# Layer 1's attention scores: one four-byte product per block, or three single-pass products of high and low parts

## The chip, the cores and the metric

The kernel runs on one core of a Trainium2 chip. TensorE (PE in the rows; its weight loads are PEld) multiplies, VectorE (DVE), ScalarE (ACT) and GpSimd (POOL) do the element work, SyncE (SP) issues transfers. The metric is the device time of one execution in microseconds (us), as the median of several runs.

## The reference, cut to what matters

The program is two transformer layers over 4 sequences of 256 rows by 256 columns. Each layer has a cross-attention part and a feed-forward part with its own causal attention and a mixture of 8 experts. What the change touches is the causal attention of layer 1, with 32 query heads and 8 key heads of 64 columns:

```
q = (h @ wq).reshape(b, s, NH, D).transpose(0, 2, 1, 3)     # NH 32, D 64
k = (h @ wk).reshape(b, s, NKV, D).transpose(0, 2, 1, 3)    # NKV 8
k = jnp.repeat(k, GROUPS, axis=1)
scores = jnp.einsum('bhqd,bhkd->bhqk', q, k) / jnp.sqrt(jnp.float32(D))
scores = jnp.where(causal, scores, jnp.finfo(scores.dtype).min)
attn = jax.nn.softmax(scores, axis=-1)
```

## The kernel before

The attention of a layer is written by `front_phase`, once for layer 0 (heads of 128 columns) and once for layer 1 (heads of 64). It is a software pipeline over units: a unit is two heads of one sequence, so layer 1 has 16 units to a sequence and 64 in all. Every engine runs its own in-order program, a loop over u, with semaphores between the engines. I call one turn of that loop an iteration.

TensorE in iteration u does `scores(u)` (line 460), projects the queries of unit u+2 and, in some iterations, a pair of keys, a block of values or a turned block of rows (line 426 for queries and keys), then transposes the probabilities of unit u-2 (line 469), multiplies them with the values for unit u-3 (lines 490 and 491) and projects the output of unit u-4 (line 507).

VectorE in iteration u takes the low part of the output of unit u-4 (line 967), takes the row maxima of the scores of unit u (line 955, four pieces, each with a read of its accumulator), inverts the sums of unit u-1 (line 963), copies the queries of unit u+2 out of PSUM (line 937), and, when there are keys in this iteration, copies them (line 941). A key job is a pair of key heads, and each of the two heads goes into both halves of the 128 rows of `kT`, hence four copies of 64 rows. GpSimd divides the exponentials by their sums (line 736).

There are 16 key jobs in layer 1: for the first sequence one ahead of the loop and one in each of iterations 2, 3 and 4, and for each later sequence c one in each of the four iterations 16(c-1)+7 to 16(c-1)+10.

All projections, turned rows and small routing products share two PSUM banks, `psQ`, through `Ring`: jobs get numbers in the order of the program, and even and odd numbers alternate between the banks. A job may start when VectorE or ScalarE has released the bank of the job two numbers ahead of it (`enter` waits for `q_free`). In an iteration with keys the ring has one query job and one key job, so each key job takes the bank of the key job before it.

Projections and the output product already work with high and low parts: a number is rounded to the format `F32R` (the high part), the rest is the low part, and `TERMS` lists the three products high-high, high-low and low-high that are added up. The scores of both layers are plain four-byte products (`F32`). In layer 1 the two heads of a unit lie in rows 0 to 63 and rows 64 to 127 of `qT`, and each head's scores are two products: 128 query rows by 128 keys, and 128 query rows by 256 keys (`PARTS`).

Of the kernel before, what the change touches and what calls it, by code (L numbers as in the profile page):

```python
# [14 lines left out]
F32 = mybir.dt.float32  # L15
# [3 lines left out]
F32R = mybir.dt.float32r  # L19
ALU = mybir.AluOpType  # L20
# [3 lines left out]
P = 128  # L24
NB, S, D = 4, 256, 256
# [168 lines left out]
def front_phase(nc, g, sem, scratch, lay):  # L194
# [3 lines left out]
    tag, hd, U, KU = f"a{lay.n}", lay.hd, lay.units, lay.kunits  # L198
    G = NB * U
    group = lay.heads // lay.kv  # L200
    HB = 2 * hd // P
    W = 3 * P
    TERMS = ((0, 0), (0, 1), (1, 0))
    PARTS = [(0, P, C_MASK + P), (P, 2 * P, C_MASK)]
    ring = Ring(lay)
# [5 lines left out]
    coef = scratch(f"{tag}_coef", [P, 12, TS])  # L211
    yb = [[scratch(f"{tag}_yb{i}_{h}", [P, KB, S], F32R) for h in range(2)] for i in range(2)]
    oT = [[scratch(f"{tag}_oT{i}_{h}", [P, HB * S], F32R) for h in range(2)] for i in range(3)]
    kT = [scratch(f"{tag}_kT{i}", [P, lay.kv, S]) for i in range(2)]
    v = [scratch(f"{tag}_v{i}", [P, TS, KW]) for i in range(2)]
    qT = [scratch(f"{tag}_qT{i}", [P, HB, S]) for i in range(3)]
    rot = [scratch(f"{tag}_rot{i}", [P, 2, S]) for i in range(2)] if lay.rope else None
    pr = [scratch(f"{tag}_p{i}", [P, 2, W]) for i in range(3)]
    prT = [scratch(f"{tag}_pT{i}", [P, 2, W]) for i in range(2)]
# [83 lines left out]
    q_free = [sem(f"{tag}_q_free{i}") for i in range(2)]  # L303
    taken = sem(f"{tag}_taken")
    roped = sem(f"{tag}_roped") if lay.rope else None
    s_mm = sem(f"{tag}_s_mm")
# [12 lines left out]
    psQ, psS, psT, psO, psW = [bank[0], bank[7]], bank[1:3], bank[3:5], bank[5], bank[6]  # L319
# [4 lines left out]
    def ready(*job):  # L324
        if lay.rope:
            return roped, ring.take(*job) + 1
        return q_free[ring.bank(*job)], ring.uses(*job) + 1

    with nc.Block() as block:
# [21 lines left out]
        def _(pe):  # L351
# [93 lines left out]
            def scores(u):  # L445
                pe.wait_ge(*ready("Q", u))
                if u % U % group == 0:
                    pe.wait_ge(*ready("K", u // U, u % U // group))
                for i in range(2):
                    if u >= 1:  # L450
                        pe.wait_ge(s_rd, 4 * u - 2 + 2 * i)
                    kv = (2 * (u % U) + i) // group
                    keysT = kT[u // U % 2]
                    for r, (c0, n, _) in enumerate(PARTS):
                        if hd == P:
                            lhs, rhs = qT[u % 3][:, i, r * P:(r + 1) * P], keysT[:, kv, 0:n]
                        else:
                            half = slice(i * hd, (i + 1) * hd)
                            lhs, rhs = qT[u % 3][half, 0, r * P:(r + 1) * P], keysT[half, kv, 0:n]
                        mm = nc.tensor.matmul(psS[i][:, c0:c0 + n], lhs, rhs, start=True, stop=True)  # L460
                    mm.then_inc(s_mm, 1)

            def turn(u):
                pe.wait_ge(p_ok, 2 * (u + 1))
                for i in range(2):
                    if u >= 1:
                        pe.wait_ge(t_sb, 2 * u - 1 + i)
                    for j in range(3):
                        mm = nc.tensor.transpose(psT[i][:, j * P:(j + 1) * P], pr[u % 3][:, i, j * P:(j + 1) * P], ident)  # L469
                    mm.then_inc(t_mm, 1)  # L470
# [335 lines left out]
        def _(dve):  # L806
# [113 lines left out]
            def take(*job):  # L920
                j = ring.bank(*job)
                dve.wait_ge(q_full[j], ring.uses(*job) + 1)
                if job[0] == "Q" and job[1] >= 3:
                    dve.wait_ge(s_mm, 2 * (job[1] - 2))
                if job[0] == "K" and job[1] >= 2:
                    dve.wait_ge(s_mm, 2 * U * (job[1] - 1))
                if lay.rope:
                    m, h = ring.take(*job), P // 2
                    ps = psQ[j][:].rearrange("p (i s) -> p i s", i=2)
                    if m >= 2:  # L930
                        dve.wait_ge(roped, m - 1)
                    nc.vector.tensor_tensor(dest(job), ps, cos.to_broadcast([P, 2, S]), ALU.mult).then_inc(taken, 1)
                    nc.vector.tensor_tensor(rot[m % 2][0:h], ps[h:P], sin[h:P].to_broadcast([h, 2, S]), ALU.mult).then_inc(taken, 1)
                    nc.vector.tensor_tensor(rot[m % 2][h:P], ps[0:h], sin[0:h].to_broadcast([h, 2, S]),
                                            ALU.mult).then_inc(q_free[j], 1)
                elif job[0] == "Q":
                    nc.vector.tensor_copy(qT[job[1] % 3][:, 0, :], psQ[j][:, 0:S]).then_inc(q_free[j], 1)
                else:
                    for i in range(2):
                        for half in range(2):  # L940
                            cp = nc.vector.tensor_copy(kT[job[1] % 2][half * hd:(half + 1) * hd, 2 * job[2] + i, :],
                                                       psQ[j][i * hd:(i + 1) * hd, 0:S])
                    cp.then_inc(q_free[j], 1)

            def maxima(u):
                for i in range(2):
# [120 lines left out]
            features(0)  # L1067
            take("K", 0, 0)
            take("Q", 0)
            take("Q", 1)  # L1070
            if lay.n == 0:
# [807 lines left out]
```

## Time and profile before

| | |
|---|---|
| median of 3 runs | 1271.79 us (1271.34 to 1273.53) |
| profiled execution, own time | 1273.4 us |
| its span, first to last instruction | 1271.6 us |
| TensorE busy in the span | 1094.5 us (86%) |
| VectorE busy | 698.2 us (55%) |
| ScalarE, GpSimd busy | 626.2 us (49%), 413.7 us (33%) |
| TensorE's mean granted clock | 0.938 |

The profiled execution is one run and lies 1.6 us above the median, with 1.8 us around its span. Busy shares are means over phases with different limits. Layer 1's attention stands at about 655 to 965 us of the span.

### The profile page before, as it was taken

To read this page: it belongs to the slowest core of one execution; us is meant where nothing else is said; L and a number is where in the kernel's file an instruction comes from. 1 tells how busy PE (TensorE), PEld (TensorE's weight loads), DVE (VectorE), ACT (ScalarE), POOL (GpSimd) and SP (SyncE) were. 2 spreads that over 40 slices of the span, in tenths; PEclk is the share of its full clock that TensorE was granted. 3 is DMA by queue.
4 is the path that set the end of the run, shared out by engine and by line. 5 is a ranking of instruction groups with operands and counts; after the bars stand their busy time and mean duration, and the time that the engine had idled before them with its cause. 6 is when DMAs were issued, how large, how long until landed. Compare 5 with 4: busy or idle time off the path is not lost. (4 is left out here: it accounts for less than half of the span.)

```text
span 1271.6 us, 21703 instructions
## 1 busy us (share of the span) xinstructions
PE 1094.5 (86%) x6440; PEld 758.3 (60%) x6440; DVE 698.2 (55%) x2496; ACT 626.2 (49%) x1797; POOL 413.7 (33%) x600
## 2 busy tenths in 40 slices
PE   3669899898399992888968999999995899999994
PEld 2559788796266560333436778777774566656652
DVE  5898978674224545799745547455553123332333
ACT  6235545555244331777966676676773332222221
POOL 3275545543200232434208344344443100000132
PEclk9989999999599995698979999999998899999998
DMA  9980000004281218000000000000014524040013
GB/s 316 286 224 2 1 18 1 18 12 204 67 309 52 100 67 315 4 1 2 1 1 1 1 2 19 2 6 13 2 43 190 169 127 197 2 199 1 17 46 133
DMA packets 38640, 100.77 MB, mean 79 GB/s; under 512 B 3008, under 2 KB 31488, under 8 KB 35840
## 3 DMA queue, kind: packets, MB, share of 16 engines
q1 hardware_dynamic: 34784, 89.13, 20.1%
q0 software_dynamic: 3744, 10.24, 2.3%
q8 instruction: 58, 0.95, 0.3%
q14 instruction: 54, 0.44, 0.1%
HBM read 67.03 MB, written 32.33 MB: 78 GB/s over the span
## 5 line engine op out<-in xcount | busy, mean ns | idle before, releaser
L1245 PE MATMUL bank<-ring,e_xsT 128*128 x552 | 264.1, 601 | 0.7 <-ACT e_xsT L1286 0.4
L587 ACT ACTIVATE a_p<-a_p,a_nmax 128x128 f32<-128x128 f32 (+1 forms) x384 | 170.1, 444 | 167.1 <-DVE a_nmax L955 166.7
L736 POOL TENSOR_TENSOR a_p<-a_p,a_rinv 128x256 f32<-128x256 f32 x192 | 154.7, 827 | 234.4 <-DVE a_rinv L963 234.0
L1319 DVE TENSOR_TENSOR e_hid<-e_up,bank 128x256 f32<-128x256 f32 x138 | 58.0, 420 | 239.4 <-ACT e_up L1293 181.1
L1293 ACT ACTIVATE e_up<-bank 128x256 f32<-128x256 f32 x138 | 52.9, 383 | 268.4 <-PE bank L1245 268.2
L1219 POOL DMA_INDIRECT ys<-rows,e_home x46 | 44.2, 960 | 362.7 <-issue 208.9
L1245 PEld LDWEIGHTS bank<-ring,e_xsT 128*128 128x128 f32 x552 | 105.3, 193 | 77.2 <-issue 70.5
L955 DVE CUSTOM_DVE_ANT_0 a_p<-bank,con 128x128 f32<-128x128 f32 (+1 forms) x384 | 115.7, 352 | 49.0 <-issue 48.5
L1264 PE MATMUL bank<-ring,e_hidT 128*128 x552 | 141.8, 380 | 0.0
L426 PE MATMUL bank<-a_yb,whi_qkv 128*128 128x256 f32 x640 | 135.6, 308 | 6.8 <-DVE a_yb L915 4.2
L426 PEld LDWEIGHTS bank<-a_yb,whi_qkv 128*128 128x128 f32 x640 | 103.8, 196 | 31.2 <-issue 23.3
L967 DVE TENSOR_TENSOR a_oT<-bank,a_oT 128x256 fp32r<-128x256 f32 (+1 forms) x96 | 49.1, 511 | 121.0 <-ACT a_oT L627 120.8
L460 PE MATMUL bank<-a_kT,a_qT 64*128 64x256 f32 (+3 forms) x768 | 109.2, 347 | 3.2 <-POOL a_qT L743 2.1
L507 PE MATMUL bank<-whi_o,a_oT 128*128 128x256 f32 x512 | 109.4, 309 | 0.0
L1264 PEld LDWEIGHTS bank<-ring,e_hidT 128*128 128x128 f32 x552 | 94.2, 190 | 7.2
L595 ACT ACTIVATE a_pT<-bank 128x384 f32<-128x384 f32 x192 | 82.0, 476 | 28.9 <-PE bank L469 28.4
L426 PE MATMUL bank<-a_yb,wlo 128*128 128x256 f32 x320 | 92.0, 288 | 0.0
L1539 DVE TENSOR_REDUCE x_nmax<-bank 128x2 f32<-128x512 f32 x128 | 81.6, 682 | 17.7 <-PE bank L1684 15.7
L507 PEld LDWEIGHTS bank<-whi_o,a_oT 128*128 128x128 f32 x512 | 81.8, 192 | 13.5 <-issue 11.1
L469 PE MATMUL bank<-con,a_p 128*128 128x128 f32 x576 | 82.0, 280 | 6.4 <-POOL a_p L736 5.7
L460 PEld LDWEIGHTS bank<-a_kT,a_qT 64*128 64x128 f32 (+1 forms) x768 | 71.7, 191 | 15.0 <-issue 3.0
L1625 ACT ACTIVATE x_pT<-bank 128x512 f32<-128x512 f32 x128 | 70.8, 608 | 18.0 <-PE bank L1696 17.8
(209 smaller groups left out, 1934.7 us busy)
## 6 DMA issues: line engine op xcount, KB each, us to landing
ring<-wm SPq DMA_DIRECT2D x6, 6144.0 KB, 17.9
xs<-g_zero SPq DMA_DIRECT2D x2, 9252.0 KB, 63.9
wraw<-wa SPq DMA_DIRECT2D x10, 1024.0 KB, 13.3
rows<-xs SPq DMA_DIRECT2D x46, 128.5 KB, 2.0
k_rep<-ctx_rep SPq DMA_DIRECT2D x4, 1024.0 KB, 5.9
keys<-k_part SPq DMA_DIRECT2D x4, 512.0 KB, 2.6
x_keys<-keys SPq DMA_DIRECT2D x4, 512.0 KB, 5.7
x_planes<-ys SPq DMA_DIRECT2D x8, 256.0 KB, 7.7
```

The costliest lines, as they stand in the source:

```text
L426: mm = nc.tensor.matmul(ps[:, i * S:(i + 1) * S], weights(wp, at, P), yb[b % 2][xp][:, k, :], start=(k == 0 and wp + xp == 0), stop=(k == ...
L460: mm = nc.tensor.matmul(psS[i][:, c0:c0 + n], lhs, rhs, start=True, stop=True)
L469: mm = nc.tensor.transpose(psT[i][:, j * P:(j + 1) * P], pr[u % 3][:, i, j * P:(j + 1) * P], ident)
L507: mm = nc.tensor.matmul(psW[:, t * D:(t + 1) * D], oT[u % 3][xp][:, i * S + t * P:i * S + (t + 1) * P], weights(wp, WO0 + c * D, D), start ...
L587: nc.scalar.activation(p, p, ACT.Exp, scale=-1.0, bias=nmax[u % 3][:, k:k + 1], accum_out=total[u % 3][:, k:k + 1]).then_inc(expd, 1)
L595: nc.scalar.activation(prT[u % 2][:, i, :], psT[i][:, 0:W], ACT.Copy).then_inc(t_sb, 1)
L736: nc.gpsimd.tensor_tensor(p, p, r[:, :, k:k + 1].to_broadcast([P, 2, n]), ALU.mult).then_inc(p_ok, 1)
L955: nc.vector.tensor_tensor_reduce(pr[u % 3][:, i, c0:c0 + n], psS[i][:, c0:c0 + n], con[:, m:m + n], -lay.scale, 3.0e38, ALU.add, ALU.min, ...
L1245: mm = nc.tensor.matmul(psH[s % 2][:], xsT[:, t, k, :], ring[:, bass.ds(w, 2 * CF)], start=(k == 0), stop=(k == KB - 1))
L1264: mm = nc.tensor.matmul(psD[s % 2][:, 0:D], hidT[s % 2][:, k, :], ring[:, bass.ds(w, D)], start=(k == 0), stop=(k == FB - 1))
L1539: nc.vector.tensor_reduce(nmax[u % 2][:, t].rearrange("p (h e) -> p h e", e=2)[:, :, e], psS[e][:].rearrange("p (h s) -> p h s", h=2), AX_ ...
L1625: nc.scalar.activation(pT[u % 4][:, q // 2, q % 2], psP[q % 2][:], ACT.Exp, scale=float(1.0 / np.sqrt(np.float32(XD)))).then_inc(expd, 1)
```

## The change

In layer 1 (`parted`, where the layer has no rotary step) the copies of queries and keys out of PSUM write the high part in `F32R`, VectorE then subtracts that high part from PSUM into a second tensor (`qTl`, `kTl`), and `scores` adds three products of parts for each block, with the heads alternating. The subtractions wait for the copies through a new semaphore, `high_in`. The bank is released after the last subtraction. Layer 0 is as it was.

```diff
-    kT = [scratch(f"{tag}_kT{i}", [P, lay.kv, S]) for i in range(2)]
+    parted = not lay.rope
+    FR = F32R if parted else F32
+    kT = [scratch(f"{tag}_kT{i}", [P, lay.kv, S], FR) for i in range(2)]
+    qT = [scratch(f"{tag}_qT{i}", [P, HB, S], FR) for i in range(3)]
+    if parted:
+        kTl = [scratch(f"{tag}_kTl{i}", [P, lay.kv, S], F32R) for i in range(2)]
+        qTl = [scratch(f"{tag}_qTl{i}", [P, HB, S], F32R) for i in range(3)]
+        high_in = sem(f"{tag}_high_in")
...
+                    if parted:
+                        continue
                     for r, (c0, n, _) in enumerate(PARTS):
...
+                if not parted:
+                    return
+                keysT = (kT[u // U % 2], kTl[u // U % 2])
+                query = (qT[u % 3], qTl[u % 3])
+                for r, (c0, n, _) in enumerate(PARTS):
+                    for kp, qp in TERMS:
+                        for i in range(2):
+                            kv, half = (2 * (u % U) + i) // group, slice(i * hd, (i + 1) * hd)
+                            mm = nc.tensor.matmul(psS[i][:, c0:c0 + n], query[qp][half, 0, r * P:(r + 1) * P], keysT[kp][half, kv, 0:n],
+                                                  start=(kp + qp == 0), stop=(kp == 1))
+                            if r == 1 and kp == 1:
+                                mm.then_inc(s_mm, 1)
...
                 elif job[0] == "Q":
-                    nc.vector.tensor_copy(qT[job[1] % 3][:, 0, :], psQ[j][:, 0:S]).then_inc(q_free[j], 1)
+                    i, m = job[1] % 3, ring.take(*job)
+                    nc.vector.tensor_copy(qT[i][:, 0, :], psQ[j][:, 0:S]).then_inc(high_in, 1)
+                    dve.wait_ge(high_in, m + 1)
+                    nc.vector.tensor_tensor(qTl[i][:, 0, :], psQ[j][:, 0:S], qT[i][:, 0, :].bitcast(F32), ALU.subtract).then_inc(q_free[j], 1)
                 else:
...
+                    c, m = job[1] % 2, ring.take(*job)
+                    parts = [(i, slice(half * hd, (half + 1) * hd), psQ[j][i * hd:(i + 1) * hd, 0:S]) for i in range(2) for half in range(2)]
+                    for i, half, ps in parts:
+                        cp = nc.vector.tensor_copy(kT[c][half, 2 * job[2] + i, :], ps)
+                    cp.then_inc(high_in, 1)
+                    dve.wait_ge(high_in, m + 1)
+                    for i, half, ps in parts:
+                        lo = nc.vector.tensor_tensor(kTl[c][half, 2 * job[2] + i, :], ps, kT[c][half, 2 * job[2] + i, :].bitcast(F32),
+                                                     ALU.subtract)
+                    lo.then_inc(q_free[j], 1)
```

The scores of one unit in TensorE's program, before: head 0 writes bank 1, head 1 bank 2; `kT` and `qT` are the turned keys and queries.

```order
L460 MATMUL bank1<-a1_kT1,a1_qT2 128x128
L460 MATMUL bank1<-a1_kT1,a1_qT2 128x256
L460 MATMUL bank2<-a1_kT1,a1_qT2 128x128
L460 MATMUL bank2<-a1_kT1,a1_qT2 128x256
```

The same unit in the changed program; `qTl` and `kTl` are the low parts.

```order
L474 MATMUL bank1<-a1_kT1,a1_qT2 128x128
L474 MATMUL bank2<-a1_kT1,a1_qT2 128x128
L474 MATMUL bank1<-a1_kT1,a1_qTl2 128x128
L474 MATMUL bank2<-a1_kT1,a1_qTl2 128x128
L474 MATMUL bank1<-a1_kTl1,a1_qT2 128x128
L474 MATMUL bank2<-a1_kTl1,a1_qT2 128x128
L474 MATMUL bank1<-a1_kT1,a1_qT2 128x256
L474 MATMUL bank2<-a1_kT1,a1_qT2 128x256
L474 MATMUL bank1<-a1_kT1,a1_qTl2 128x256
L474 MATMUL bank2<-a1_kT1,a1_qTl2 128x256
L474 MATMUL bank1<-a1_kTl1,a1_qT2 128x256
L474 MATMUL bank2<-a1_kTl1,a1_qT2 128x256
```

Four instructions became twelve, and the second head no longer stands behind both products of the first.

An iteration with keys on VectorE, before, from the end of the maxima to the first work of the next iteration; the output part (`oT`) there is the one for which TensorE's value and output products wait.

```order
L963 RECIPROCAL a1_rinv0<-a1_sum0 128x4
L937 COPY a1_qT0<-bank7 128x256
L941 COPY a1_kT1<-bank0 64x256 x4
L967 TENSOR_TENSOR a1_oT1_1<-bank5,a1_oT1_0 128x256
```

The same place in the changed program.

```order
L987 RECIPROCAL a1_rinv0<-a1_sum0 128x4
L954 CAST a1_qT0<-bank7 128x256
L956 TENSOR_TENSOR a1_qTl0<-bank7,a1_qT0 128x256
L961 CAST a1_kT1<-bank0 64x256 x4
L965 TENSOR_TENSOR a1_kTl1<-bank0,a1_kT1 64x256 x4
L991 TENSOR_TENSOR a1_oT1_1<-bank5,a1_oT1_0 128x256
```

One subtraction follows the copy of the queries and four follow the copies of the keys, all ahead of the next output part.

## Rows read from the trace of the kernel before

**Rows 1.** The page: span, and busy time of each engine.

```profile
span 1271.6 us, 21703 instructions
PE 1094.5 (86%) x6440; PEld 758.3 (60%) x6440; DVE 698.2 (55%) x2496; ACT 626.2 (49%) x1797; POOL 413.7 (33%) x600
```

**Rows 2.** Windows: start of layer 1, three key iterations, plain iterations; busy us, clock.

```profile
655.00:661.00 6.00, 5.46 (x26) 4.75 (x26) 2.54 (x6) 3.97 (x3) 0.00 (x0) 0.50 0.00 0
776.46:791.02 14.56, 14.56 (x121) 11.76 (x121) 11.14 (x52) 9.00 (x33) 8.83 (x10) 1.00 0.12 38
800.00:835.00 35.00, 35.00 (x291) 27.05 (x288) 16.89 (x107) 23.94 (x90) 15.21 (x26) 1.00 0.01 1
```

**Rows 3.** Timeline: one key iteration and the next one's start (start us, us taken).

```profile
781.31 0.93 PE L460 MATMUL bank<-a_kT,a_qT 64*128 64x128 f32 x8
782.18 0.51 PE L426 MATMUL bank<-a_yb,whi_qkv 128*128 128x256 f32 x2
782.28 0.28 DVE L955 CUSTOM_DVE_ANT_0 a_p<-bank,con 128x128 f32<-128x128 f32 x1 [0.90 <-issue]
783.49 0.39 DVE L937 COPY a_qT<-bank 128x256 f32<-128x256 f32 x1
783.59 0.28 PE L426 MATMUL bank<-a_yb,wlo 128*128 128x256 f32 x1
783.71 0.82 PE L469 MATMUL bank<-con,a_p 128*128 128x128 f32 x6
783.91 1.73 DVE L941 COPY a_kT<-bank 64x256 f32<-64x256 f32 x4
...
785.81 0.42 DVE L967 TENSOR_TENSOR a_oT<-bank,a_oT 128x256 fp32r<-128x256 f32 x1 [0.17 <-ACT a_oT L627]
...
786.17 0.93 PE L460 MATMUL bank<-a_kT,a_qT 64*128 64x128 f32 x8
...
787.85 0.40 PE L426 MATMUL bank<-a_yb,whi_qkv 128*128 128x256 f32 x2
```

**Rows 4.** Groups by line and shape, 700 to 960 us: busy us, mean ns.

```profile
L469 PE MATMUL bank<-con,a_p 128*128 128x128 f32 x336 | 46.8, 276 | 0.9 <-POOL a_p L736 0.9
L460 PE MATMUL bank<-a_kT,a_qT 64*128 64x256 f32 x224 | 34.0, 377 | 0.0
L967 DVE TENSOR_TENSOR a_oT<-bank,a_oT 128x256 fp32r<-128x256 f32 x55 | 23.3, 424 | 77.3 <-ACT a_oT L627 77.3
```

**Rows 5.** Timeline of TensorE, narrow windows inside the scores of one unit.

```profile
786.17 0.39 PE L460 MATMUL bank<-a_kT,a_qT 64*128 64x128 f32 x2
786.17 0.50 PE L460 MATMUL bank<-a_kT,a_qT 64*128 64x128 f32 x4
786.49 0.61 PE L460 MATMUL bank<-a_kT,a_qT 64*128 64x256 f32 x4
```

**Rows 6.** Timeline of TensorE, the scores of one unit of layer 0.

```profile
205.11 1.48 PE L460 MATMUL bank<-a_kT,a_qT 128*128 128x128 f32 x8
```

**Rows 7.** Timeline of TensorE in the cross-attention part: two-byte transposes of 128 columns.

```profile
559.94 0.62 PE L1653 MATMUL bank<-x_ident,x_xq 128*128 128x128 bf16 x8
```

**Rows 8.** Timeline of VectorE and TensorE ahead of the loop of layer 1.

```profile
656.51 1.73 DVE L941 COPY a_kT<-bank 64x256 f32<-64x256 f32 x4 [1.76 <-PE bank L426]
658.30 0.79 PE L426 MATMUL bank<-a_yb,whi_qkv 128*128 128x256 f32 x2 [0.54 <-DVE a_kT L941]
659.87 1.66 PE L460 MATMUL bank<-a_kT,a_qT 64*128 64x128 f32 x8
```

**Rows 9.** Timeline, the first key iterations: VectorE, GpSimd, TensorE.

```profile
670.06 1.73 DVE L941 COPY a_kT<-bank 64x256 f32<-64x256 f32 x4
...
672.74 3.17 POOL L736 TENSOR_TENSOR a_p<-a_p,a_rinv 128x256 f32<-128x256 f32 x4
...
685.49 0.63 PE L413 MATMUL bank<-con,a_xr 128*128 128x128 f32 x4 [2.79 <-ACT a_xr L559]
```

**Rows 10.** TensorE's waits from 655 to 965 us: total, times, longest.

```profile
PE bank L362 <- DVE a_qT L937: 4.5, 2, 2.3
```

More of the change, by code:

```diff
@@ L213, in front_phase @@
     oT = [[scratch(f"{tag}_oT{i}_{h}", [P, HB * S], F32R) for h in range(2)] for i in range(3)]
-    kT = [scratch(f"{tag}_kT{i}", [P, lay.kv, S]) for i in range(2)]
+    parted = not lay.rope
[6 more added lines that the diff above has]
+        high_in = sem(f"{tag}_high_in")
     v = [scratch(f"{tag}_v{i}", [P, TS, KW]) for i in range(2)]
-    qT = [scratch(f"{tag}_qT{i}", [P, HB, S]) for i in range(3)]
     rot = [scratch(f"{tag}_rot{i}", [P, 2, S]) for i in range(2)] if lay.rope else None
@@ L453, in scores @@
                     keysT = kT[u // U % 2]
+                    if parted:
+                        continue
                     for r, (c0, n, _) in enumerate(PARTS):
[L455 to L460, printed above, removed]
-                    mm.then_inc(s_mm, 1)
+                        mm = nc.tensor.matmul(psS[i][:, c0:c0 + n], qT[u % 3][:, i, r * P:(r + 1) * P], keysT[:, kv, 0:n],
+                                              start=True, stop=True)
+                    mm.then_inc(s_mm, 1)
+                if not parted:
[10 more added lines that the diff above has]
+                                mm.then_inc(s_mm, 1)
             def turn(u):
@@ L936, in take @@
                 elif job[0] == "Q":
-                    nc.vector.tensor_copy(qT[job[1] % 3][:, 0, :], psQ[j][:, 0:S]).then_inc(q_free[j], 1)
-                else:
[L939 to L943, printed above, removed]
+                    i, m = job[1] % 3, ring.take(*job)
+                    nc.vector.tensor_copy(qT[i][:, 0, :], psQ[j][:, 0:S]).then_inc(high_in, 1)
+                    dve.wait_ge(high_in, m + 1)
+                    nc.vector.tensor_tensor(qTl[i][:, 0, :], psQ[j][:, 0:S], qT[i][:, 0, :].bitcast(F32), ALU.subtract).then_inc(q_free[j], 1)
+                else:
+                    c, m = job[1] % 2, ring.take(*job)
[8 more added lines that the diff above has]
+                    lo.then_inc(q_free[j], 1)
             def maxima(u):
```

## The prediction

> **What bounds the kernel now.** I read the page first, then windows over layer 1's attention, then the timeline of one iteration. On the page TensorE is busy 86% of the span and VectorE 55% [rows 1], so TensorE is the likely bound, but a mean says nothing about the stage that changes. The windows do [rows 2]. Over 35 us of plain iterations TensorE is busy for all 35.00 us and VectorE for 16.89. Over three iterations with key jobs TensorE is again busy throughout (14.56 of 14.56 us), and VectorE for 11.14, or 3.7 us of each 4.85. So this stage goes at TensorE's pace, and what the change saves or costs on TensorE counts in full. VectorE has room in a plain iteration, and about 1.1 us of it in an iteration with keys. The reader should keep that second number: the change hands VectorE five subtractions there.
>
> **TensorE: what the scores cost now.** One unit's scores take 0.86 us, from their start to the first projection after them (781.31 to 782.18) [rows 3]. Eight matmul records stand for four instructions, so each four-byte product runs as two passes. Are the two heads side by side already? The narrow windows say yes [rows 5]: two matmuls of 128 columns begin within 0.02 us, and all four of that shape have begun before any of 256, although in the program head 0's product of 256 keys stands ahead of everything of head 1. Layer 0 gives the same answer from outside [rows 6]: its same eight passes, on all 128 rows and so one after the other, need 1.48 - 0.38 = 1.10 us from the first start to the last (0.38 is the mean of the last one [rows 4]), against 0.93 - 0.38 = 0.55 in layer 1. Half the time: the halves of the rows overlap now. Alternating the heads in the program can't gain that again.
>
> Here a rule of the Trainium skill speaks for the change. Its page "TensorE: Matmul & The Clock Gate", Part 3, "What overlaps and what doesn't", has matmuls starting strictly in program order; by it head 1 would now begin behind head 0's wide product, and alternating would be worth up to 1.10 - 0.55 = 0.55 us a unit. The narrow windows disagree, with head 1 starting 0.01 to 0.02 us behind head 0.
>
> A pass of 256 columns follows the one before at (0.61 - 0.38) = 0.23 less the 0.01 between the heads, 0.22 us [rows 4, 5]; a pass of 128 columns at (0.50 - 0.39) = 0.11 [rows 5]. Per half the passes are 2 x 0.11 + 2 x 0.22 = 0.66, and 0.20 of the 0.86 is for the ends of the block.
>
> **TensorE: what they will cost.** Each half gets six steps, three of 128 columns and three of 256. A single pass of 256 columns in the high and low format has a row: a pair of line 426 takes 0.40 and a single record 0.28, so one follows the other at 0.12 us [rows 3]. A step of 128 columns in that format, with 64 rows, isn't in the trace. Nearest are the four-byte transposes, one pass, 128 columns, a new weight each: six in 0.82, so (0.82 - 0.276) / 5 = 0.11 [rows 3, 4]. The passes of 128 columns in the present scores stand at the same 0.11, so I read it as the floor that loading 128 four-byte weight columns sets. Below it stand the two-byte transposes, (0.62 - 0.22) / 7 = 0.06 [rows 7] (0.22 is about the length of one of them); above it the two passes that a 128-column product takes now, 2 x 0.11 = 0.22. I take 0.11, the row that is nearest in bytes and columns. The block is then 3 x 0.11 + 3 x 0.12 + 0.20 = 0.89 us, 0.03 more than now. I call this difference s. Its ends are 3 x 0.06 + 0.36 + 0.20 = 0.74, s = -0.12, and 3 x 0.22 + 0.36 + 0.20 = 1.22, s = +0.36. TensorE pays 64 s over the units: +1.9 us for 0.03.
>
> A second rule speaks for the change. The Trainium skill's page "FP8 and Floating Point Precision", section "TensorE Precision Notes", has true four-byte products as four passes through the array; three single passes would be three quarters of the 0.66, and the block 0.70 us instead of 0.89. The trace shows two records per product, a wide one nearly twice a wide single pass (0.22 to 0.12), a narrow one no longer than a transpose (0.11 to 0.11), so the saving is there for the wide ones only.
>
> **VectorE: what is added.** The subtraction has its own row: PSUM less a high part into the high and low format, 256 columns, is line 967, 0.424 us [rows 4]. The four copies of keys on 64 rows take 1.73, 0.43 each [rows 3], and I charge a subtraction on 64 rows 0.424 too. The new wait between a copy and its subtraction has no row; it lies between nothing and the 0.17 us for which line 967 sits when it is released by ScalarE [rows 3]. I take 0.05, since nothing crosses to another engine. So queries cost +0.47 in each iteration, and keys +4 x 0.424 + 0.05 = +1.75 in 16 places. Behind them on VectorE wait the next output part and the next maxima, and on TensorE the next job in the same bank.
>
> A plain iteration has room: an iteration is 4.14 us (4.86 less six key steps of 0.12), of which 16.89 / 35.00 or 2.0 us is busy, and 0.47 more changes nothing that TensorE waits for.
>
> An iteration with keys does not. Now the copies of keys end at 783.91 + 1.73 = 785.64, and the next key projection, which needs that bank, starts its matmuls at 787.85, its weights 0.12 earlier [rows 3]. That is 2.09 of slack, and the release moves by 0.47 + 1.75 = 2.22: 0.13 late. VectorE's whole chain in such an iteration becomes 0.42 (line 967) + 1.21 (782.28 to 783.49, maxima and inverse) + 0.42 (783.49 to 783.91, queries) + 0.47 + 1.73 + 1.75 = 6.00 us, against TensorE's 786.17 - 781.31 = 4.86 plus s [rows 3]. From the second key job on VectorE starts the next iteration late and sets the pace, and TensorE loses 1.14 - s at each of the third and fourth key projections and at the value job that next takes that bank. One batch of four costs 0.13 - s + 3 x (1.14 - s) = 3.4 us for s = 0.03. There are three batches, 10.3 us. In two of them a small routing product (ranks) has its bank freed 0.47 later and its follow-up on VectorE delays the keys; I add 0.3 each, 0.6.
>
> **The start of layer 1.** Here the queries of unit 1 wait for the bank of the first keys (0.54 idle, released by line 941) [rows 8], so the +1.75 shows in full. The granted clock is 0.50 there, that is 1.2 GHz [rows 2], and the matmuls of the first block take 1.66 instead of 0.93 [rows 3, 8]. With the columns that dear, streaming three quarters of them gives back a quarter, 0.4. Net +1.35.
>
> **The first batch of keys** (iterations 2 to 4) is mostly covered. Its first copies run 670.06 to 671.79 [rows 9]; with 2.22 more, VectorE reaches the maxima and inverse of iteration 3 some 2.1 later. GpSimd divides two units from 672.74 [rows 9], and the second half of that row needs this inverse: it would start near 675.3 instead of 674.3, 1.0 late. GpSimd's chain then runs through a weight split to the row that ends TensorE's 2.79 us idle time at 685.49 [rows 9]. TensorE's own lateness is hidden in that idle time, so +1.0.
>
> **Turned outputs.** Twice TensorE waits 4.5 us in all for the copy of queries before it may turn a finished output (line 362 behind line 937) [rows 10]. Each grows by 0.47: +0.9.
>
> **The sum.** 1.9 + 10.3 + 0.6 + 1.35 + 1.0 + 0.9 = 16.0 us; as a formula, 52 s + 14.5 (64 s, less the 12 s that the three batches absorb). On the profiled 1273.4 that is 1289.4; the median lies 1.6 below that execution, so I forecast **1288 us**. Nothing later absorbs it: the experts' first weights are fetched after the last query projection, which shifts too.
>
> **Rivals.** (a) *The narrow products run no faster than their two passes do now.* s = 0.36, VectorE has less to add to (TensorE 5.22 per key iteration): the formula gives 33, or 1305. For it: no narrow single pass of this format is in the trace. Against: wide ones stream 256 columns in 0.12.
>
> (b) *No floor under the narrow steps, so that only streamed columns count.* The block is 0.74 by the two-byte steps, or three quarters of 0.66, plus 0.20, 0.70. s = -0.12 to -0.16: 8.3 to 6.2 us, 1278 to 1280. For it: the wide steps do scale so. Against: every four-byte 128-column step in the trace stands at 0.11. This is also what the skill's four passes would give.
>
> (c) *Faster.* The formula turns at s = -0.28, a block of 0.58 us. That takes both narrow steps of 0.06 and the 0.20 of the ends gone, because projections and scores now share one format: 3 x 0.06 + 0.36 = 0.54, s = -0.32, 2 us faster, 1270. Against: line 469, a plain four-byte product, follows line 426 in the usual 0.12 (783.59 to 783.71) [rows 3], so format alone makes no gap; the gap goes with the 64-row shape, which stays.
>
> (d) *VectorE's lateness stays hidden in the batches* (the bank isn't what TensorE next needs): only 1.9 + 1.35 + 1.0 + 0.9 remain, 5 us, 1277. Against: the bank order is fixed, and the slack of 2.09 is measured.
>
> **How the numbers follow.** Forecast as costed, 1284 to 1293 (the new wait at 0.17 adds some 3): 0.56. (a) 0.14. (b) 0.10. (c) 0.08. (d) 0.07. Between these and no change: 0.05. The range 1277 to 1305 leaves out (c), no change, and the far tail of (a). The measurement tells changes of about 0.2%, 2.5 us. (c) lies just there; I count 0.07 of it as faster and the rest as the same: faster 0.07, same 0.06, slower 0.87.
>
> **What would show it.** In the profile after: scores of a unit at 0.89 us to the next projection, with pairs of heads still starting together; subtractions of 0.42; in the iterations that follow a key job, TensorE idle before the key or value projection, released by the subtraction of keys (line 965), near 1.1 us each after the first; plain iterations at 4.14 to 4.17. A block at 1.2 proves (a), at 0.7 (b). If no wait on line 965 shows, the VectorE chain is wrong.

## The result, and the profile after

The change makes the kernel slower: 1291.2 us (median of 4 runs, 1289.78 to 1294.21) against 1272.66 (4 runs, 1271.34 to 1274.24) measured with it, ratio 1.0148, 95% interval 1.0125 to 1.0172. That is 18.5 us; the forecast was 16.

The page of the profiled execution of the changed kernel gives busy times that answer to [rows 1]. That execution took 1294.2 us, the slowest of the four and 3.0 over their median.

```profile
span 1292.4 us, 22358 instructions
PE 1103.9 (85%) x6696; PEld 775.9 (60%) x6696; DVE 748.8 (58%) x2624; ACT 624.8 (48%) x1797; POOL 413.8 (32%) x600
```

VectorE has 50.6 us more to do, TensorE 9.4, and the span grew by 20.8: over half of the loss is time in which TensorE is not busy. The windows that answer to [rows 2] show where: three pieces of the start of layer 1, two key iterations, four plain iterations, and the end of one late iteration.

```profile
657.00:663.00 6.00, 3.24 (x13) 2.98 (x14) 4.09 (x10) 4.58 (x3) 0.00 (x0) 0.50 0.00 0
663.00:669.00 6.00, 6.00 (x29) 5.16 (x29) 3.38 (x16) 1.86 (x8) 0.00 (x0) 0.50 0.00 0
669.00:675.00 6.00, 6.00 (x47) 4.54 (x46) 2.94 (x22) 3.60 (x13) 2.63 (x3) 0.93 0.02 4
711.64:723.30 11.66, 10.26 (x89) 8.37 (x88) 11.30 (x45) 5.75 (x23) 3.21 (x5) 1.00 0.01 1
747.88:764.49 16.61, 16.61 (x153) 13.67 (x153) 9.96 (x58) 11.51 (x45) 6.62 (x9) 1.00 0.01 2
953.00:957.02 4.02, 4.02 (x20) 2.86 (x20) 0.43 (x1) 1.36 (x3) 1.46 (x2) 0.58 0.02 4
```

In plain iterations TensorE is still busy throughout, with VectorE at 9.96 of 16.61 us. In the two key iterations the roles are exchanged: VectorE is busy for 11.30 of 11.66 us and TensorE idles for 1.40. One such iteration, with the row that opens the next one's scores, answers to [rows 3]:

```profile
716.50 1.72 DVE L961 CAST a_kT<-bank 64x256 fp32r<-64x256 f32 x4
717.47 0.33 PE L474 MATMUL bank<-a_kT,a_qT 64*128 64x128 f32 x2
717.64 0.27 PE L474 MATMUL bank<-a_kT,a_qTl 64*128 64x128 f32 x2
717.75 0.28 PE L474 MATMUL bank<-a_kTl,a_qT 64*128 64x128 f32 x2
717.86 0.33 PE L474 MATMUL bank<-a_kT,a_qT 64*128 64x256 f32 x2
718.03 0.28 PE L474 MATMUL bank<-a_kT,a_qTl 64*128 64x256 f32 x2
718.15 0.28 PE L474 MATMUL bank<-a_kTl,a_qT 64*128 64x256 f32 x2
718.25 1.73 DVE L965 TENSOR_TENSOR a_kTl<-bank,a_kT 64x256 fp32r<-64x256 f32 x4
718.35 0.51 PE L432 MATMUL bank<-a_yb,whi_qkv 128*128 128x256 f32 x2
720.01 0.42 DVE L991 TENSOR_TENSOR a_oT<-bank,a_oT 128x256 fp32r<-128x256 f32 x1
720.03 0.50 PE L432 MATMUL bank<-a_yb,whi_qkv 128*128 128x256 f32 x2 [0.70 <-DVE a_kTl L965]
723.30 0.33 PE L474 MATMUL bank<-a_kT,a_qT 64*128 64x128 f32 x2
```

The block of scores runs from 717.47 to the projection at 718.35, 0.88 us; before it was 0.86. The heads start in pairs (x2 in each row). The key projection at 720.03 waits for the last subtraction of the key job before it, which ends at 719.98. The iteration lasts 723.30 - 717.47 = 5.83 us, against 4.86 before.

The waits of TensorE over layer 1 (655 to 990 us: total, times, longest) answer to [rows 10]:

```profile
PE bank L432 <- DVE a_kTl L965: 7.2, 7, 2.3
PE bank L368 <- DVE a_qTl L956: 5.5, 2, 2.8
PE bank L485 <- POOL a_p L752: 3.6, 4, 1.4
PE bank L446 <- DVE a_kTl L965: 2.1, 3, 0.7
PE bank L386 <- DVE a_qTl L956: 1.1, 2, 0.5
```

**Where the time went.** From the timelines I took the first weight load of each unit's scores, so the length of every iteration, and subtracted the same iteration of the kernel before. The runs are told of in the next section. Plain is the mean over 23 iterations without other jobs; the other columns are what is left after taking this mean off each of their iterations. Numbers are us against the kernel before; every trace is one execution.

| run | plain | it. 0 | 1 to 6 (first batch) | 7 to 14 | 21 | 23 to 30 | 37 | 39 to 46 | 57 |
|---|---|---|---|---|---|---|---|---|---|
| changed kernel | 0.020 | 1.26 | 1.18 | 2.95 | 0.43 | 3.02 | 0.49 | 3.02 | 2.06 |
| scores alone | 0.020 | -1.24 | 0.11 | 0.03 | -0.04 | 0.05 | 0.00 | 0.03 | -0.03 |
| low parts alone | 0.000 | 0.74 | 1.05 | 2.99 | 0.48 | 3.08 | 0.56 | 3.07 | 0.54 |
| no key subtractions | 0.020 | -1.24 | 0.08 | 0.03 | 0.43 | 0.50 | -1.15 | 0.49 | 0.50 |
| heads one after the other | 0.300 | 1.26 | -0.10 | 1.58 | -0.39 | 1.63 | -1.86 | 1.63 | -0.32 |
| part by part | 0.027 | 1.27 | 1.19 | 2.93 | 0.42 | 2.98 | 0.42 | 2.99 | 2.04 |
| key jobs spread | 0.035 | 1.26 | 2.08 | 1.43 | 1.85 | 1.41 | 0.48 | 1.29 | 0.50 |
| three key copies | 0.020 | 1.27 | 1.41 | 0.03 | 0.45 | 1.22 | -1.14 | 1.11 | 0.51 |
| both | 0.020 | 0.29 | 1.21 | 0.03 | 1.59 | 0.51 | 0.43 | 0.48 | 0.50 |

For the changed kernel: 63 x 0.020 = 1.3 for the block, 2.95 + 3.02 + 3.02 = 9.0 for the key batches, 1.2 for the first batch, 0.9 for iterations 21 and 37, 2.1 for iteration 57, 1.3 for iteration 0. Ahead of the loop another 1.76 comes in, in the rows that answer to [rows 8]:

```profile
659.12 1.73 DVE L961 CAST a_kT<-bank 64x256 fp32r<-64x256 f32 x4 [1.76 <-PE bank L432]
660.88 1.73 DVE L965 TENSOR_TENSOR a_kTl<-bank,a_kT 64x256 fp32r<-64x256 f32 x4
662.66 0.80 PE L432 MATMUL bank<-a_yb,whi_qkv 128*128 128x256 f32 x2 [2.30 <-DVE a_kTl L965]
664.24 0.47 PE L474 MATMUL bank<-a_kT,a_qT 64*128 64x128 f32 x2
```

TensorE's wait there is 2.30 us instead of 0.54. In all 17.5 us are lost from the first projection to the last scores of layer 1. The remaining 3.3 us of the span's 20.8 lie outside it: layer 1's first projection starts 2.6 us later, after phases that are the same in both programs, and what follows takes 0.7 longer.

### The profile page after: what moved, and what is told of

Read it like the earlier page. It is cut to its first block and busy times, and to the rows that moved or that the text cites. A ratio compares the mean times of both kernels' runs of the same rounds, so it can differ in the third digit from the quotient of the medians.

```text
span 1292.4 us, 22358 instructions
## 1 busy us (share of the span) xinstructions
PE 1103.9 (85%) x6696; PEld 775.9 (60%) x6696; DVE 748.8 (58%) x2624; ACT 624.8 (48%) x1797; POOL 413.8 (32%) x600
## 5 line engine op out<-in xcount | busy, mean ns | idle before, releaser
L485 PEld LDWEIGHTS bank<-con,a_p 128*128 128x128 f32 x576 | 69.1, 147 | 10.0 <-POOL a_p L752 7.4
L523 PE MATMUL bank<-wlo,a_oT 128*128 128x256 f32 x256 | 72.1, 282 | 0.0
```

Source lines behind the costliest of these rows:

```text
L523: mm = nc.tensor.matmul(psW[:, t * D:(t + 1) * D], oT[u % 3][xp][:, i * S + t * P:i * S + (t + 1) * P], weights(wp, WO0 + c * D, D), start ...
```

## The experiments

Each was measured beside runs of the kernel before; that kernel's median was 1270.9 us for the first four below, 1272.3 for the three "part by part", "the kernel before, alternated" and "narrow products plain", and 1272.0 for the other four. Ratios are to the kernel before, and where a difference in us stands beside a ratio it is worked out from the ratio, which is not exactly that of the medians.

**Scores alone.** Does the block by itself cost what the sum says?

```diff
-                keysT = (kT[u // U % 2], kTl[u // U % 2])
-                query = (qT[u % 3], qTl[u % 3])
+                keysT = (kT[u // U % 2], kT[u // U % 2])
+                query = (qT[u % 3], qT[u % 3])
...
-                    for i, half, ps in parts:
-                        lo = nc.vector.tensor_tensor(kTl[c][half, 2 * job[2] + i, :], ps, ...
...
```

> Three products and alternating heads as in the changed kernel, but no subtraction on VectorE: the low parts are left out, and the products read the high part in their place. My theory (TensorE's block is 0.03 us dearer, all else is VectorE's doing): the kernel before plus 64 x 0.03 = 1.9 us, 1274.6 us, block 0.89 us, no wait for the key bank. Rival (the block is what slows the kernel): 1285 us or more. Rival (three single passes are cheaper than two double ones): below 1271 us.

Measured 1274.14 us, ratio 1.0018 (1.0001 to 1.0036): 2.3 us over the kernel before, with 0.1 to 4.6 in the interval. Plain iterations are 0.020 longer, no other column of the table is longer by more than 0.11, and of waits on keys only the 0.5 us at the start is left that the kernel before has too. The twelve products alone cost almost nothing and gain nothing.

**Low parts alone.** VectorE does all of the new work, TensorE the old scores.

```diff
-                for r, (c0, n, _) in enumerate(PARTS):
-                    for kp, qp in TERMS:
...
+                for i in range(2):
+                    kv, half = (2 * (u % U) + i) // group, slice(i * hd, (i + 1) * hd)
+                    for r, (c0, n, _) in enumerate(PARTS):
+                        mm = nc.tensor.matmul(psS[i][:, c0:c0 + n], qT[u % 3][half, 0, r * P:(r + 1) * P].bitcast(F32),
+                                              kT[u // U % 2][half, kv, 0:n].bitcast(F32), start=True, stop=True)
...
```

> All copies and subtractions of the changed kernel on VectorE, but the scores are the two four-byte products per head of the kernel before, read from the high parts; the low parts are left out of the scores. My theory: the key batches lose 0.1 + 3 x 1.0 us each, the start 1.8 us and a late clock, so 1289 us, about 2 us below the changed kernel, block 0.86 us. Rival (the block is the cause): 1273 us, as before.

Measured 1287.91, ratio 1.0131 (1.0107 to 1.0154), 16.7 us over the kernel before, with TensorE's waits as in the changed kernel:

```profile
PE bank L432 <- DVE a_kTl L961: 7.4, 7, 2.3
PE bank L368 <- DVE a_qTl L952: 5.6, 2, 2.9
```

The two halves, 2.3 and 16.7, add up to 19.0, as near to the 18.5 of the whole as the intervals can tell.

**No key subtractions.** The changed kernel without the keys' low parts, the queries' kept; the third product reads the high keys.

```diff
-                keysT = (kT[u // U % 2], kTl[u // U % 2])
+                keysT = (kT[u // U % 2], kT[u // U % 2])
...
-                    dve.wait_ge(high_in, m + 1)
+                    dve.wait_ge(high_in, job[1] + 1)
...
-                    cp.then_inc(high_in, 1)
-                    dve.wait_ge(high_in, m + 1)
-                    for i, half, ps in parts:
-                        lo = nc.vector.tensor_tensor(kTl[c][half, 2 * job[2] + i, :], ps, kT[c][half, 2 * job[2] + i, :].bitcast(F32),
-                                                     ALU.subtract)
-                    lo.then_inc(q_free[j], 1)
+                    cp.then_inc(q_free[j], 1)
```

> As the changed kernel, but the four subtractions of keys are left out, and the third product reads the high keys in place of the low ones; the queries keep theirs. My theory (the bank of the keys, held for the subtractions, is the place): the three batches' 9.3 us, the 1.8 us at the start and the late clock behind it (1.3 us) go; what stays is the block (1.9 us) and the bank of the queries at two turned outputs (0.9 us): 1276 us, and no wait for the key bank over 0.1 us. Rival (VectorE's load as a whole, 64 query subtractions of 0.47 us): 1285 us.

Measured 1274.37, ratio 1.0031 (1.0014 to 1.0047), 3.9 us. The queries' 64 subtractions show in the table at iterations 21, 23, 39 and 57, 0.43 to 0.50 each; the 64 of the keys carry almost all of the rest.

**Heads one after the other.** The prediction said that alternating the heads can't gain, since they overlap in any order. This issues the same twelve products, head 0's six first.

```diff
-                for r, (c0, n, _) in enumerate(PARTS):
-                    for kp, qp in TERMS:
-                        for i in range(2):
+                for i in range(2):
+                    for r, (c0, n, _) in enumerate(PARTS):
+                        for kp, qp in TERMS:
```

> The twelve products of a unit stand head after head again, nothing else differs from the changed kernel. My theory (the halves of the rows overlap whatever the order in the program): the block from the first score matmul to the next projection stays at 0.89 us, the time at that of the changed kernel, 1291 us, within 2 us. Rival (alternating is what makes the heads overlap): the heads follow one another, the block grows by about 0.69 us, and 64 units less the part that the key batches absorb give 52 x 0.69 = 36 us, 1327 us.

Measured 1299.87, ratio 1.0213 (1.0186 to 1.024): neither. The timeline of one unit, in a narrow window and behind it the end of the block:

```profile
827.71 0.33 PE L474 MATMUL bank<-a_kT,a_qT 64*128 64x128 f32 x1
827.87 0.27 PE L474 MATMUL bank<-a_kT,a_qTl 64*128 64x128 f32 x1
827.98 0.28 PE L474 MATMUL bank<-a_kTl,a_qT 64*128 64x128 f32 x1
827.99 0.32 PE L474 MATMUL bank<-a_kT,a_qT 64*128 64x128 f32 x1
...
828.87 0.39 PE L432 MATMUL bank<-a_yb,whi_qkv 128*128 128x256 f32 x1
```

Head 1's first product starts 0.28 us behind head 0's, together with head 0's third and ahead of its three wide ones. So the heads overlap, but late, and the block takes 1.16 us. With twelve instructions to a unit the order does matter. The stalls behind VectorE shrink at the same time (7 to 14: 1.58 instead of 2.95), because a slower TensorE waits less.

**Part by part.** How far ahead of its turn can the other head start?

```diff
-                    for kp, qp in TERMS:
-                        for i in range(2):
+                    for i in range(2):
+                        for kp, qp in TERMS:
```

> The changed kernel with the heads alternating every three products (head 0's three narrow ones, head 1's three narrow ones, then the wide ones likewise) instead of every product. Theory (TensorE can start an instruction of the other half a few places ahead of its turn, so that three products of head 0 ahead are covered and six are not): block 0.89 to 0.95, time 1291 to 1295. Rival (any block of one head's products ahead makes the other head trail, as much as six did): block about 1.17, time 1298 to 1300.

Measured 1292.05, ratio 1.0159 (1.0131 to 1.0187), like the changed kernel. The block, from its first row to the projection:

```profile
826.06 0.34 PE L474 MATMUL bank<-a_kT,a_qT 64*128 64x128 f32 x2
...
826.95 0.51 PE L432 MATMUL bank<-a_yb,whi_qkv 128*128 128x256 f32 x2
```

0.89 us, and both heads' first products begin together although two of head 0's stand between them in the program. Three products ahead are covered, six are not.

**The kernel before, alternated.** The prediction's statement itself, on the four-byte products.

```diff
+                if hd < P:
...
+                    for r, (c0, n, _) in enumerate(PARTS):
+                        for i in range(2):
+                            kv, half = (2 * (u % U) + i) // group, slice(i * hd, (i + 1) * hd)
+                            mm = nc.tensor.matmul(psS[i][:, c0:c0 + n], qT[u % 3][half, 0, r * P:(r + 1) * P], kT[u // U % 2][half, kv, 0:n], start=True, stop=True)
...
```

> The kernel before, its four four-byte products of a unit issued alternating: both heads' product of 128 keys, then both heads' of 256. No high and low parts. Theory (the prediction's: with four instructions the heads lie beside each other in either order): block 0.86, time as before, 1271 to 1273. Rival (the order counts here too, as in the run with the twelve products head after head, where the second head trailed by 0.28 us): the block falls to 0.75 or less and the time by 64 x 0.11 = 7 us or more, about 1265.

Measured 1272.14 against 1272.25, ratio 0.9996 (0.9978 to 1.0014). Alternating four instructions gains nothing, as predicted.

**Wide narrow products.** Is the narrow step at its weight load's pace?

```diff
-                            mm = nc.tensor.matmul(psS[i][:, c0:c0 + n], query[qp][half, 0, r * P:(r + 1) * P], keysT[kp][half, kv, 0:n],
+                            mm = nc.tensor.matmul(psS[i][:, c0:c0 + 2 * P], query[qp][half, 0, r * P:(r + 1) * P], keysT[kp][half, kv, 0:2 * P],
```

> The scores' narrow products stream 256 key columns instead of 128, nothing else changes (the extra columns hold the scores of keys that the causal mask leaves out, and the wide product overwrites them). Theory (a step of 128 columns stands at its weight load's 0.11 us, one of 256 at 0.12): the block goes from 0.89 to about 0.92, and the time by at most 64 x 0.03 = 1.9 us over the changed kernel, about 1292 to 1293. Rival (steps go by streamed columns): a block of about 0.89 + 3 x 0.06 = 1.07, plain iterations 0.18 longer, 52 x 0.18 = 9 us over the changed kernel, about 1300.

Measured 1293.56, ratio 1.0162 (1.0139 to 1.0184). The block, from its first row to the projection:

```profile
823.90 0.39 PE L474 MATMUL bank<-a_kT,a_qT 64*128 64x256 f32 x2
...
824.79 0.51 PE L432 MATMUL bank<-a_yb,whi_qkv 128*128 128x256 f32 x2
```

0.89 us, with a third more columns than the changed kernel streams. Plain iterations grow by 0.013. The narrow single passes are not paid by their columns.

**Narrow products plain.** If so, the narrow ones should stay four-byte products.

```diff
+                for i in range(2):
+                    kv, half = (2 * (u % U) + i) // group, slice(i * hd, (i + 1) * hd)
+                    nc.tensor.matmul(psS[i][:, 0:P], qT[u % 3][half, 0, 0:P].bitcast(F32), kT[u // U % 2][half, kv, 0:P].bitcast(F32),
+                                     start=True, stop=True)
                 for r, (c0, n, _) in enumerate(PARTS):
-                    for kp, qp in TERMS:
+                    for kp, qp in (TERMS if r else ()):
...
```

> As the run with the scores alone (no subtractions, low parts left out, products read high parts), but the products of 128 keys are one four-byte product each instead of three single passes; those of 256 keys stay three single passes. It leaves out the low parts, so it prices instructions only. Theory (a narrow step of either format stands at its weight load's 0.11 us, so only the wide products gain): block 2 x 0.11 + 3 x 0.12 + 0.20 = 0.78, against 0.89 with all products parted and 0.86 before: 64 x 0.11 = 7 us under that run, about 1267, 5 under the kernel before. Rival (the narrow four-byte passes cost more beside single passes, or changing format costs at the seam): block 0.86 or more, 1272 or more.

Measured 1269.0 against 1272.25, ratio 0.9978 (0.9959 to 0.9997); the scores alone stood at 1.0018. The block:

```profile
823.24 0.49 PE L472 MATMUL bank<-a_kT,a_qT 64*128 64x128 f32 x4
823.49 0.60 PE L478 MATMUL bank<-a_kT,a_qT 64*128 64x256 f32 x6
824.01 0.51 PE L432 MATMUL bank<-a_yb,whi_qkv 128*128 128x256 f32 x2
```

0.77 us as expected (0.78), and plain iterations are 0.087 shorter than before. By its interval it is a little faster than the kernel before (0.03 to 0.41%), but it leaves the low parts out; no run that makes them comes below the kernel before.

**Key jobs spread.** Is it the sum of VectorE's work over neighbouring iterations?

```diff
-          Layer(1, 32, 8, 1024, False, ACT.Relu, None, 3, 5, (-1, 2, 3, 4), (7, 8, 9, 10), (11, 12))]
+          Layer(1, 32, 8, 1024, False, ACT.Relu, None, 3, 5, (-1, 2, 4, 6), (7, 9, 11, 13), (8, 10))]
```

> The key projections of a group stand at iterations 0, 3, 5 and 7 of a batch instead of close together, the value projections moved with them; all arithmetic as in the changed kernel. Theory (VectorE's 5.83 us chain in a key iteration is over TensorE's 4.88, so key jobs in successive iterations stall TensorE about 1 us each; a plain iteration between them has 2 us of VectorE's time free): the stalls behind the key subtraction in the three later batches go, some 9 us, and about 1282 to 1284 is left. Rival (the stall belongs to each key job by itself, the bank being freed too late whatever lies between): the waits behind the key subtraction stay at about 1 us each, and the time at 1291.

Measured 1287.4, ratio 1.0138 (1.0115 to 1.0162). That is 3.8 us under the changed kernel's median where 7 to 9 were expected, and 1.3 by the ratios, whose intervals overlap: a gain in time is not shown. The waits of TensorE do change:

```profile
PE bank L485 <- POOL a_p L752: 5.4, 5, 2.0
PE bank L432 <- DVE a_kTl L965: 2.3, 1, 2.3
```

Of the key projections' waits only the one at the start is left, so the rival falls. But each batch still costs 1.3 to 1.4: 7 to 14 partly behind a value job's bank (0.7), the other two 0.45 behind the routing product and most of the rest behind GpSimd's division. GpSimd runs four indirect transfers there, which wait for VectorE's routing slots (`a_slot`); VectorE makes these behind the key subtractions, so they come late, and the division starts at 792.09, right behind the last transfer (791.10 to 792.06). A bank is not the only thing that a late VectorE holds up. At iteration 21 another 1.4 went to the clock: its window 769.50 to 773.90 shows 0.65 (more on this at the end).

**Three key copies.** Two of the four copies become one on 128 rows, and so the subtractions.

```diff
+                            kv = kv // 2 + (KU if kv % 2 != i else 0)
...
-                    parts = [(i, slice(half * hd, (half + 1) * hd), psQ[j][i * hd:(i + 1) * hd, 0:S]) for i in range(2) for half in range(2)]
+                    own, other = job[2], KU + job[2]
+                    parts = [(own, slice(0, P), psQ[j][:, 0:S]), (other, slice(0, hd), psQ[j][hd:P, 0:S]), (other, slice(hd, P), psQ[j][0:hd, 0:S])]
...
```

> Two of the four 64-row key copies and two of the four subtractions become one on 128 rows each, by another order of the keys' tiles; batches stand as in the changed kernel. Theory (the sum of VectorE's chain decides): the chain falls from 5.83 by 2 x 0.42 to about 5.0 us, against 4.88 of TensorE, so the batches' stalls shrink to about 0.1 each, and the start of layer 1 gives back 0.4 to 0.8: about 1280 to 1282. Rival (it is the new wait between copy and subtraction, or the release by the last subtraction, that is late): more than half of the stalls stay, 1286 or more.

Measured 1282.53, ratio 1.0085 (1.0062 to 1.0108). VectorE's copies and subtractions in a key iteration, and what follows:

```profile
711.73 1.28 DVE L963 CAST a_kT<-bank 128x256 fp32r<-128x256 f32 x3
713.05 1.29 DVE L967 TENSOR_TENSOR a_kTl<-bank,a_kT 128x256 fp32r<-128x256 f32 x3
```

2 x 0.44 us less VectorE work in an iteration, and iterations 7 to 14 cost 0.03 instead of 2.95: the sum of VectorE's work decides there, and the rival falls. The two later batches still cost 1.1 to 1.2, of which 0.47 is the routing product and most of the rest a wait for GpSimd, whose indirect transfers stand in the same iterations.

**Both.**

> Both edits together: the key projections apart, and three copies and three subtractions instead of four and four. Theory: what is left over the kernel before is the block (2 to 3 us), the start (1 to 2), the first batch and the turned outputs (1 to 2): 1278 to 1280. Rival (another cost than VectorE's in the batches, which neither edit touches): as the better of the two edits alone, or worse.

The edits are those of the two runs above. Measured 1281.46, ratio 1.0085 (1.0062 to 1.0108). The later batches are clean but for the routing product (0.51 and 0.48). Over the 1278 to 1280 expected it is 1 to 3 us; iteration 21 lost 1.2 to the clock here. In time it is no better than three copies alone, which have the same ratio, so the rival does not fall by the time; only the traces show the later batches cleaner (0.5 for 1.1 to 1.2).

## Why the prediction was right, and where it was not

**The block: right.** 0.88 to 0.89 us, where 0.89 was forecast, and 1.3 us in all for 1.9. The floor under the narrow steps, read from the four-byte transposes, holds by both tests of it (wider products cost 0.013, plain ones save 0.11 a unit). The other reading that the prediction gives for it, the passes of the kernel before, does not bear it: they double from 0.11 to 0.22 with their columns, and (0.50 - 0.39) compares the ends of two rows, while from start to start the two narrow passes and the wide one stand 0.21 and 0.11 apart (786.17, 786.38, 786.49). That the floor is the load of the weights is argued: the weight loads of the block above do start 0.11 us apart (717.47, 717.58, 717.69 and on), but no run has narrower weights. The 0.20 for the ends is right only as a sum: the new steps are 0.17, 0.11, 0.11, 0.17, 0.12 and 0.20 to the projection. Rival (a) would have made the block 1.2, (b) 0.7 and (c) 0.58; all three fall.

**Alternating can't gain: right for the kernel before, too wide as a statement.** The alternated kernel before shows no difference. But the changed kernel needs some alternation: its twelve products head after head cost some 8 us over it (ratio 1.0213 to 1.0148). The Trainium skill's page "TensorE: Matmul & The Clock Gate", Part 3, "What overlaps and what doesn't", has matmuls start strictly in program order; the part-by-part run disagrees (head 1 starts with head 0's first, past two products that stand ahead of it), and in the run head after head three were passed over.

**The key batches: right in mechanism for the first of the three, in part for the other two, and 1.9 us too dear.** 10.3 + 0.6 was forecast, 9.0 measured, 0.9 of it the routing products (0.47 each where 0.3 was taken). The subtractions have their price. Groups of the changed kernel, 700 to 980 us:

```profile
L956 DVE TENSOR_TENSOR a_qTl<-bank,a_qT 128x256 fp32r<-128x256 f32 x56 | 23.8, 424 | 1.9
L965 DVE TENSOR_TENSOR a_kTl<-bank,a_kT 64x256 fp32r<-64x256 f32 x48 | 20.3, 422 | 0.9
```

What was mis-sized is VectorE's chain: 5.83 us for an iteration that it paces, not 6.00. From start to start in the timeline its pieces are 0.35 (low output part, 714.17 to 714.52; 0.42 was taken), 1.21, 0.43, 0.34 (query subtraction, 716.16 to 716.50; 0.47 taken), 1.75 and 1.76. An instruction that the next one doesn't wait for is followed before its busy time is over, so a busy time is too long a step; where the next one waits, as the subtraction at 718.25 does for the copy that ends at 718.22, the new wait takes 0.03, where 0.05 was taken. Three steps of 5.83 - 4.87 = 0.96 give the 2.9 of the first of these batches, with an idle time of TensorE of 0.70 in each where "near 1.1" was forecast. In the other two the fourth key projection does not stall, and the iteration of the third loses 1.57 and 1.47 us, for the most part not behind the bank but behind the division, which GpSimd makes late for the reason told with the key jobs spread:

```profile
794.69 0.50 PE L432 MATMUL bank<-a_yb,whi_qkv 128*128 128x256 f32 x2 [0.34 <-DVE a_kTl L965]
796.43 0.87 PE L485 MATMUL bank<-con,a_p 128*128 128x128 f32 x6 [0.77 <-POOL a_p L752]
```

That path, from the late VectorE over the routing slots to GpSimd, was not in the sum; the total of these two batches comes out near it all the same. Rival (d) falls: of the 9.3 us of waits for the key subtractions (7.2 and 2.1), 4.2 lie in the three batches.

**The first batch and the turned outputs: right.** 1.2 for 1.0, and 0.92 for 0.9. In the first batch TensorE waits 1.47 and 1.38 us for key subtractions, but of the 2.79 us idle time behind it 1.90 is still left, so this lateness was hidden, as forecast.

**The start of layer 1: wrong in its second half.** The wait grew by 1.76 (1.75 forecast), but "streaming three quarters of them gives back a quarter, 0.4" failed: the first block takes 665.82 - 664.24 = 1.58 us at half clock, as before 1.59, and the run with wider narrow products also 1.58. Columns aren't what these steps are paid by there either. And the clock rose later: the window from 663 to 669 shows 0.50, and iteration 0 is 1.26 longer. The term was 3.0 instead of 1.35. In the profiles, one of each, the three runs with single passes and no key subtractions have iteration 0 shorter than before, 3.1 to 3.2 instead of 4.42 us (4.51 in the kernel before, alternated), and every run with key subtractions has it longer, by 0.3 to 1.3; so the late subtraction goes with the late clock, but part of this may be the scatter told of at the end.

**Iteration 57 was not in the sum.** It cost 2.1. The query subtraction makes GpSimd's indirect transfers start later, and TensorE waits 1.37 us for GpSimd's division instead of 0.87. The transfers first, the waits behind them, each for the kernel before and the changed kernel:

```profile
927.94 1.07 POOL L767 DMA_INDIRECT xs<-a_xd,a_slot  x1 [0.59 <-POOL a_xd L757]
946.39 1.07 POOL L783 DMA_INDIRECT xs<-a_xd,a_slot  x1 [1.15 <-DVE a_slot L1037]
934.50 0.87 PE L469 MATMUL bank<-con,a_p 128*128 128x128 f32 x6 [0.87 <-POOL a_p L736]
952.96 1.36 PE L485 MATMUL bank<-con,a_p 128*128 128x128 f32 x6 [1.37 <-POOL a_p L752]
```

The first transfer starts 3.85 us ahead of iteration 57 before, and 3.33 after. That is 0.5, as in the run without key subtractions. The other 1.5 is the clock, 0.58 in the window behind this wait; before it was at full speed there:

```profile
934.50:937.01 2.51, 2.51 (x20) 1.91 (x21) 0.36 (x1) 1.70 (x5) 1.50 (x2) 1.00 0.02 7
```

The run with three copies waits the same 1.37 us there, keeps a clock of 1.00 and loses 0.51, so the 1.5 does not follow from the wait; of the other runs only part by part has it too.

So that the total came out near is in part luck, since errors offset: 0.6 and 1.9 too much for block and batches, 1.7 and 2.1 too little for the start and iteration 57. The sum of the terms in the two traces is 17.5, against 16.0. The medians' 18.5 can't be split in this way: both profiled executions are slower than their medians, and no trace shows an execution at the median.

## What to carry to other kernels

Before replacing one four-byte product by three single passes, compare the step of a single pass with the step that it can't go under, here the 0.11 us at which the weight loads follow each other: a unit lost 0.11 us with the products of 128 columns and gained 0.09 with those of 256. Then look at who makes the parts: VectorE's sum in the busiest iteration, added end to end against TensorE's, told the largest part of this loss, and fewer, taller copies recovered some two fifths of it (ratio 1.0148 to 1.0085). A wait removed in one place has to be followed to the next consumer of the same late engine, here GpSimd's division.

## What was not expected of the hardware

**The clock after a wait is not fixed by the wait.** In iteration 37 TensorE waits 2.33 us for a copy in the kernel before, and 2.77 and 2.85 for the subtraction in the run with three copies and the changed kernel. The windows behind these waits: the kernel before in two pieces, three copies, the changed kernel.

```profile
839.40:841.90 2.50, 2.13 (x12) 1.80 (x14) 1.04 (x4) 2.23 (x9) 2.25 (x4) 0.65 0.00 0
841.90:843.95 2.05, 2.05 (x12) 1.35 (x13) 0.28 (x2) 1.03 (x3) 0.25 (x1) 0.60 0.00 0
```

```profile
846.45:849.40 2.95, 2.95 (x25) 2.35 (x25) 1.23 (x3) 2.56 (x9) 1.75 (x3) 1.00 0.02 6
```

```profile
854.29:858.79 4.50, 4.50 (x24) 3.50 (x24) 1.23 (x3) 2.56 (x9) 1.75 (x3) 0.63 0.02 4
```

Means of 0.60 to 0.65 say that the clock was at the lower of its two levels (0.50, 1.2 GHz) for most of these windows in the kernel before and the changed kernel; with three copies it stays at 1.00, though that wait is longer than the one of the kernel before. Behind the waits of iterations 21, 37 and 57 this is worth 1.2 to 1.6 us each in the table, and up to 2.5 in iteration 0, and it comes and goes with small shifts of the program. No edit owns it, and with one trace of each kernel it can't be told what of it the program sets and what differs between executions of one program: the four of the changed kernel had mean granted clocks of 0.930, 0.932, 0.935 and 0.936, and times of 1294.2, 1292.1, 1289.8 and 1290.3 us. What decides it was not tried.

**TensorE starts products of the other row half ahead of their turn,** past two of them without a delay that shows; with six of them ahead it starts past the last three, 0.28 us late.
